# Attention's last steps on VectorE: statistics of the second half before the next layer norm of the first half

## The chip, the cores and the metric

The kernel runs on all 8 cores of one Trainium2 chip. Each core computes one of the 8 batch items (1024 rows of 128 features), and the cores exchange nothing. The metric is device time in microseconds of the slowest core. A core has five engines with queues of their own: TensorE (PE; its weight loads are shown apart as PEld), VectorE (DVE), ScalarE (ACT), GpSimd (POOL) and SyncE (SP, which issues the DMAs). Every engine works its queue in order; engines wait for one another through semaphores.

## The reference

Four blocks follow one another. Each normalises `x` over its features, applies a ReLU, computes something from the result and adds that to `x`:

```
h = relu(layernorm(x));  x = x + L0(h, adj)    # chunked attention, 4 heads, then a layer norm of its own
h = relu(layernorm(x));  x = x + L1(h, adj)    # graph attention, elu
h = relu(layernorm(x));  x = x + L2(h, adj)    # graph attention
h = relu(layernorm(x));  x = x + L3(h, adj)    # two dense layers with graph attention
```

What matters here is the end of L0 and the beginning of L1:

```
out = ctx @ Wo.T + bo + h                      # z
out = (out - mean(out)) * rsqrt(var(out) + eps) * gamma + beta     # L0's own norm
x   = x + out
h   = relu((x - mean(x)) * rsqrt(var(x) + eps))                    # the next norm
Wh  = h @ W;   e = leaky(Wh @ a[:D] + (Wh @ a[D:]).T)              # L1 begins
```

## The kernel before, in words

The 1024 rows of a core lie as 8 tiles of 128 rows on the 128 partitions. Attention works through them in pieces of 512, 256 and 256 rows. So three groups of tiles come out of it one after the other: tiles 0 to 3 (the first half), tiles 4 and 5 (called `second` in the code), tiles 6 and 7 (`third`). The pre-norm values of tile t are `z(t)`. For the first half they lie in SBUF and their statistics are long done when this stage begins. For the other two groups they lie in PSUM, written by TensorE at L1036 (`second`) and by the last matmuls of L1049 (`third`).

For each group VectorE has the same work. `z_norm.vector_statistics` takes mean and variance of z: one BN_STATS per tile (L175), one BN_AGGR per tile (L120), one addition of eps (L124). GpSimd then raises the variances to the power -1/2 (L137, `gpsimd_rstd`); this is the factor. `vector_centre` (L1368) computes (z - mean) * gamma, and `vector_x` (L1379) multiplies that by the factor and adds it to x. After `second` `vector_centre` also waits for its own last tile and signals TensorE that the PSUM bank is free.

The next norm takes the same steps on x: `next_norm.vector_statistics` (L116, L120, L124) on VectorE, then a factor on GpSimd (L137). Then tiles 0 to 5 are normalised on ScalarE: VectorE makes -mean * factor for a whole group in one instruction (L148, `vector_minus_mr`), and ScalarE computes relu(factor * x + that) tile by tile (L154). Tiles 6 and 7 are normalised on VectorE itself (L142, `vector_scale`).

L1, named `gat1`, then begins. TensorE takes the tiles in pairs: it turns a pair's normalised rows (L235), ScalarE copies them out with a ReLU (`gat_hT`, L240), TensorE multiplies them for `gat_s2row` (L247) and for `gat_H` (L258), and ScalarE copies those out (L268, L272). TensorE's queue holds the turns and the L247 products of pairs 0 and 1, their L258 products, 8 dummy transposes (L1735), and only then the turns and products of pairs 2 and 3. VectorE's first step of L1 (`gat_y`, L287) needs `gat_s2row` of all four pairs.

All orders are written out by hand in the code; there is no scheduler. For VectorE it is `vector_tail`, for GpSimd the loop over factors at the end of `gpsimd`.

Of the kernel before, what the change touches and what calls it, by code (L numbers as in the profile page):

```python
# [23 lines left out]
NT = N // P  # L24
# [5 lines left out]
HALF_TILES = HALF // P  # L30
# [862 lines left out]
class Attention:  # L893
# [532 lines left out]
    def vector_tail(self, dve, next_norm):  # L1426


        z_norm = self.z_norm
        second, third = range(HALF_TILES, HALF_TILES + LAST), range(NT - LAST, NT)  # L1430
        job = lambda *j: self.vector_job(dve, j)
        self.vector_add(dve, 2, 2)
        job("sumsT", 4, 0)
        job("R", 2, 3)
        job("R", 3, 0)
        job("R", 3, 1)
        job("R", 4, 0)
        self.vector_add(dve, 2, 3)
        job("R", 4, 1)
        for t in range(HALF_TILES):  # L1440
            self.vector_x(dve, t)
        next_norm.vector_statistics(dve, 0, HALF_TILES)
        z_norm.vector_statistics(dve, second[0], second[-1] + 1)
        next_norm.vector_minus_mr(dve, 0, HALF_TILES)
        for t in second:
            self.vector_centre(dve, t)
        z_norm.vector_statistics(dve, third[0], NT)
        for t in second:
            self.vector_x(dve, t)
        for t in third:  # L1450
            self.vector_centre(dve, t)
        next_norm.vector_statistics(dve, second[0], second[-1] + 1)
        for t in third:
            self.vector_x(dve, t)
        next_norm.vector_statistics(dve, third[0], NT)
        next_norm.vector_minus_mr(dve, second[0], second[-1] + 1)
        for t in third:
            next_norm.vector_scale(dve, t)


    def gpsimd(self, pool, next_norm):
        w = self.w
        pool.memset(w["minus_half"][:], -0.5).then_inc(self.consts_made, 1)
        pool.memset(w["ident_t"][:], 0.0).then_inc(self.consts_made, 1)
        pool.memset(self.hot[:], 0.0).then_inc(self.consts_made, 1)
        pool.memset(w["far"][:], FAR).then_inc(self.consts_made, 1)
        pool.memset(w["lowest"][:], LOWEST_WEIGHT).then_inc(self.consts_made, 1)
        pool.memset(w["minus1"][:], -1.0).then_inc(self.consts_made, 1)
        pool.memset(w["minus_clip"][:], -CLIP).then_inc(self.consts_made, 1)
        pool.wait_ge(self.consts_made, CONSTS)  # L1470
        pool.affine_select(out=w["ident_t"][:], in_=w["ident_t"][:], compare_op=ALU.not_equal, fill=1.0, base=0,
                           pattern=[[-1, P]], channel_multiplier=1).then_inc(w["ident_made"], 1)
        pool.memset(self.hot[:, QC - 1:QC], 1.0).then_inc(self.hot_made, 1)
        for t in (0, HALF_TILES):
            self.norm.gpsimd_rstd(pool, w["minus_half"], t, t + HALF_TILES)
        pool.memset(self.recT[:].rearrange("p a t n -> p (a t n)"), 0.0).then_inc(self.rec_cleared, 1)
        pool.wait_ge(w["ident_made"], 1)
        heads = w["ident"].rearrange("p (h s i) -> p h s i", h=HEADS, s=2)
        for i in range(QC):
            pool.tensor_tensor(self.select[:, i, :].rearrange("p (h d) -> p h d", h=HEADS),  # L1480
                               heads[:, :, 0, i:i + 1].broadcast_to([P, HEADS, D]),
                               heads[:, :, 1, i:i + 1].broadcast_to([P, HEADS, D]), ALU.add).then_inc(self.select_made, 1)
        self.gpsimd_setup(pool)
        second, third = (HALF_TILES, NT - LAST), (NT - LAST, NT)
        for norm, (t0, t1) in ((self.z_norm, (0, HALF_TILES)), (next_norm, (0, HALF_TILES)), (self.z_norm, second),
                               (self.z_norm, third), (next_norm, second), (next_norm, third)):
            norm.gpsimd_rstd(pool, w["minus_half"], t0, t1)

# [318 lines left out]
```

## Time and profile before

| | |
|---|---|
| time, median of 3 runs | 260.77 us (259.54 to 261.09) |
| the profiled execution's own time | 261.11 us |
| its span, first to last instruction, slowest core (core 3) | 259.3 us |
| spans of the eight cores | 254.9 to 259.3 us |
| busy share of the span: PE, PEld | 88%, 67% |
| DVE, ACT, POOL | 74%, 62%, 13% |

The profiled execution is 0.34 us above the median, and 1.8 us of it lie outside the span. A busy share is a mean over stages with different limits, so it doesn't tell what this stage waits for. The stage in question runs from about 88 us to 102 us of core 3's span. Times in the views below are microseconds from the start of the span of the core that is shown.

### The profile page before, as it was taken

To read this page: it belongs to the slowest core of one execution; us is meant where nothing else is said; L and a number is where in the kernel's file an instruction comes from. 1 tells how busy PE (TensorE), PEld (TensorE's weight loads), DVE (VectorE), ACT (ScalarE), POOL (GpSimd) and SP (SyncE) were. 2 spreads that over 40 slices of the span, in tenths; PEclk is the share of its full clock that TensorE was granted. 3 is DMA by queue.
4 is the path that set the end of the run, shared out by engine and by line. 5 is a ranking of instruction groups with operands and counts; after the bars stand their busy time and mean duration, and the time that the engine had idled before them with its cause. 6 is when DMAs were issued, how large, how long until landed. Compare 5 with 4: busy or idle time off the path is not lost.

```text
span 259.3 us, 4734 instructions; the slowest of 8 cores (254.9 to 259.3 us)
## 1 busy us (share of the span) xinstructions
PE 228.5 (88%) x1718; PEld 174.2 (67%) x1718; DVE 192.1 (74%) x491; ACT 160.1 (62%) x279; POOL 32.6 (13%) x66
## 2 busy tenths in 40 slices
PE   6889989999799968898885898999999999779991
PEld 6534323344354947697874797887988888559991
DVE  2798598999998983999775999640495433399975
ACT  2178599777985745586863776634503242559993
POOL 2500600000010041004320024210000000000041
PEclk9999799999999988999999999999899999999999
DMA  6996244000225000000000000000000000000002
GB/s 140 284 312 183 91 152 162 1 3 3 81 83 162 4 0 1 0 3 1 4 0 0 0 3 0 4 0 0 0 3 0 0 3 1 0 0 4 0 3 81
DMA packets 4759, 11.46 MB, mean 44 GB/s; under 512 B 384, under 2 KB 2432, under 8 KB 4608
## 3 DMA queue, kind: packets, MB, share of 16 engines
q1 hardware_dynamic: 4736, 11.16, 14.3%
q8 instruction: 14, 0.23, 0.3%
q14 instruction: 9, 0.07, 0.1%
HBM read 10.63 MB, written 0.52 MB: 43 GB/s over the span
## 4 chain that ended last, share of the span: by engine, by line
PE 36%; DVE 32%; issue 16%; ACT 11%; POOL 2%; DMA 1%; DVEq 0%; ACTq 0%; POOLq 0%; SPq 0%
DVE gat_y L287 9%; PE psum L764 7%; PE psum L1082 5%; DVE gat_t L303 3%; PE psum L1110 3%; PE psum L1105 3%; DVE clip_high L645 3%; ACT att_wt L1167 2%; PE psum L247 2%; DVE att_wt L1279 2%; POOL ln_rstd L137 2%; PE psum L570 2%; DVE ln_stats L116 1%; DMA x<-in_x 1%; PE psum L997 1%
## 5 line engine op out<-in xcount | busy, mean ns | idle before, releaser
L1279 DVE SCALAR_TENSOR_TENSOR att_wt<-att_wt,clip_high 128x1024 f32<-128x1024 f32 x32 | 37.7, 1219 | 5.5 <-ACT att_wt L1167 5.5
L1167 ACT ACTIVATE att_wt<-psum,bounds 128x1024 f32<-128x1024 f32 x32 | 34.0, 1115 | 6.6 <-PE psum L1082 6.4
L473 PE MATMUL psum<-gat_H,gat_prT 128*128 128x128 f32 x256 | 31.9, 278 | 0.1
L450 PE MATMUL psum<-ident,gat_pr 128*128 128x128 f32 x192 | 25.6, 276 | 6.1 <-ACT gat_pr L384 6.1
L473 PEld LDWEIGHTS psum<-gat_H,gat_prT 128*128 128x128 f32 x256 | 29.9, 192 | 0.7 <-ACT gat_prT L391 0.3
L137 POOL TENSOR_TENSOR ln_rstd<-ln_var_eps,minus_half 128x1 f32<-128x1 f32 (+2 forms) x21 | 18.6, 887 | 82.9 <-DVE ln_var_eps L124 82.8
L764 PE MATMUL psum<-fc_H,clip_high 128*128 128x257 f32 x128 | 28.8, 380 | 0.0
L384 ACT ACTIVATE gat_pr<-gat_t,gat_shift 128x1024 f32<-128x1024 f32 x16 | 18.4, 1151 | 15.3 <-DVE gat_shift L307 8.5
L450 PEld LDWEIGHTS psum<-ident,gat_pr 128*128 128x128 f32 x192 | 21.1, 141 | 8.8 <-ACT gat_pr L384 8.6
L764 PEld LDWEIGHTS psum<-fc_H,clip_high 128*128 128x128 f32 x128 | 24.1, 190 | 3.3
L391 ACT ACTIVATE gat_prT<-psum 128x1024 f32<-128x1024 f32 x24 | 24.2, 1009 | 0.0
L287 DVE CUSTOM_DVE_ANT_0 gat_y<-gat_s2row,nbias 128x1024 f32<-128x1024 f32 x16 | 19.4, 1213 | 5.2 <-ACT gat_s2row L268 5.2
L1082 PE MATMUL psum<-att_qT,att_kT 32*128 32x256 f32 (+1 forms) x192 | 18.5, 485 | 2.3 <-ACT att_wt L1167 2.2
L303 DVE SCALAR_TENSOR_TENSOR gat_t<-gat_s2row,gat_H,gat_y 128x1024 f32<-128x1024 f32 x16 | 20.4, 1277 | 0.0
L1110 PE MATMUL psum<-att_wt,att_hot 128*32 128x512 f32 x128 | 17.6, 622 | 0.4 <-ACT att_sums_sb L1176 0.4
L1105 PE MATMUL psum<-att_wt,att_vn 128*32 128x256 f32 (+1 forms) x192 | 17.6, 470 | 0.0
L1082 PEld LDWEIGHTS psum<-att_qT,att_kT 32*128 32x128 f32 x192 | 8.5, 189 | 13.3 <-ACT att_wt L1167 10.4
L710 ACT ACTIVATE fc_ev<-fc_v 128x256 f32<-128x256 f32 x8 | 3.3, 418 | 21.9 <-DVE fc_v L670 21.9
L473 PE MATMUL psum<-hand_H,gat_prT 128*128 128x128 f32 x128 | 15.5, 276 | 0.0
L473 PEld LDWEIGHTS psum<-hand_H,gat_prT 128*128 128x128 f32 x128 | 14.8, 192 | 0.1
L142 DVE TENSOR_SCALAR y<-x,ln_mean_var,ln_rstd 128x128 f32<-128x128 f32 x26 | 8.7, 381 | 6.5 <-POOL ln_rstd L137 6.4
L493 POOL TENSOR_TENSOR gat_part<-gat_rv,fc_o_less 128x128 f32<-128x128 f32 x8 | 3.7, 474 | 70.3 <-DVE gat_t L303 66.5
(170 smaller groups left out, 406.7 us busy)
## 6 DMA issues: line engine op xcount, KB each, us to landing
adj<-in_adjT SPq DMA_DIRECT2D x8, 512.0 KB, 7.4
adj<-in_adj SPq DMA_DIRECT2D x8, 512.0 KB, 3.4
later<-in_later SPq DMA_DIRECT2D x1, 1421.5 KB, 13.9
x<-in_x SPq DMA_DIRECT2D x2, 256.0 KB, 3.7
out_x<-x SPq DMA_DIRECT2D x4, 128.0 KB, 1.8
first<-in_first SPq DMA_DIRECT2D x1, 257.0 KB, 4.7
```

What stands on the lines that cost most here:

```text
L137: pool.tensor_tensor(self.rstd[:, t0:t1], self.var_eps[:, t0:t1], minus_half[:, t0:t1], ALU.pow).then_inc(self.rstd_made, t1 - t0)
L287: dve.tensor_tensor_reduce(self.m["y"][:, t % 2, :], self.s2row[:], self.nbias[:, t, :], 0.25, LOWEST, ALU.subtract, ALU.max, self.u[:, t: ...
L303: dve.scalar_tensor_tensor(out=self.m["t"][:, t % 2, :], in0=self.s2row[:], scalar=self.H[:, t, MINUS_S1:MINUS_S1 + 1], in1=self.m["y"][:, ...
L391: act.activation(self.m["prT"][:, t % 2, :], self.turned(t), ACT.Copy).then_inc(self.prT_made, 1)
L450: last = pe.transpose(self.turned(t)[:, j * P:(j + 1) * P], self.m["pr"][:, t % 3, j * P:(j + 1) * P], self.w["ident"])
L473: last = pe.matmul(self.acc(t), self.m["prT"][:, t % 2, j * P:(j + 1) * P], self.H[:, j, 0:F], start=(j == 0), stop=(j == NT - 1))
L764: last = pe.matmul(self.acc(t), self.prT[:, j, t * P:(t + 1) * P], self.H[:, j, 2:W2 + 3], start=(j == 0), stop=(j == NT - 1))
L1082: last = pe.matmul(self.scores[:, h, s * width:(s + 1) * width], self.qkT["k"][own, c * P:(c + 1) * P], self.qkT["q"][own, start:start + w ...
L1105: pe.matmul(ctx[h * D:(h + 1) * D, cols], self.vn[:, c, h * D:(h + 1) * D], self.wt[:, u % WT_RING, h, cols], start=True, stop=True, tile_ ...
L1110: last = pe.matmul(self.sums[h * D:(h + 1) * D, :], self.hot[:, QC - 1 - i:QC - 1 - i + D], self.wt[:, u % WT_RING, h, :], start=(i == 0), ...
L1167: act.activation(self.wt[:, u % WT_RING, 2 * p:2 * p + 2, :], self.scores[:, 2 * p:2 * p + 2, :], ACT.Exp, bias=self.w["minus_clip"][:], s ...
L1279: dve.scalar_tensor_tensor(out=wt, in0=wt, scalar=LOWEST_WEIGHT, in1=high, op0=ALU.max, op1=ALU.min).then_inc(self.wt_made, 1)
```

## The change

Two lists are put in another order; no instruction is added, removed or altered in shape. On VectorE, after `vector_x` of the first half, the statistics of z for tiles 4 and 5 come before the next norm's statistics of tiles 0 to 3, and the statistics of z for tiles 6 and 7 come right behind these. `vector_minus_mr` of tiles 0 to 3 moves behind `vector_centre` and `vector_x` of tiles 4 and 5. The next norm's statistics of tiles 4 and 5 move behind `vector_x` of tiles 6 and 7. On GpSimd the factor of z for tiles 4 and 5 comes before the next norm's factor of tiles 0 to 3.

```
         for t in range(HALF_TILES):
             self.vector_x(dve, t)
+        z_norm.vector_statistics(dve, second[0], second[-1] + 1)
         next_norm.vector_statistics(dve, 0, HALF_TILES)
-        z_norm.vector_statistics(dve, second[0], second[-1] + 1)
-        next_norm.vector_minus_mr(dve, 0, HALF_TILES)
+        z_norm.vector_statistics(dve, third[0], NT)
         for t in second:
             self.vector_centre(dve, t)
-        z_norm.vector_statistics(dve, third[0], NT)
         for t in second:
             self.vector_x(dve, t)
+        next_norm.vector_minus_mr(dve, 0, HALF_TILES)
         for t in third:
             self.vector_centre(dve, t)
-        next_norm.vector_statistics(dve, second[0], second[-1] + 1)
         for t in third:
             self.vector_x(dve, t)
+        next_norm.vector_statistics(dve, second[0], second[-1] + 1)
         next_norm.vector_statistics(dve, third[0], NT)
...
-        for norm, (t0, t1) in ((self.z_norm, (0, HALF_TILES)), (next_norm, (0, HALF_TILES)), (self.z_norm, second),
+        for norm, (t0, t1) in ((self.z_norm, (0, HALF_TILES)), (self.z_norm, second), (next_norm, (0, HALF_TILES)),
                                (self.z_norm, third), (next_norm, second), (next_norm, third)):
```

VectorE before, from behind `vector_x` of tiles 0 to 3 to L148 of the same tiles (`att_z` is attention's own norm, `ln1` the next one; x4 are tiles 0 to 3, the first x2 of a step is tiles 4 and 5, the next x2 tiles 6 and 7):

```order
L116 BN_STATS ln1_stats<-x 128x6 x4
L120 BN_AGGR ln1_mean_var<-ln1_stats 128x2 x4
L124 TENSOR_SCALAR ln1_var_eps<-ln1_mean_var 128x4
L175 BN_STATS att_z_stats<-psum 128x6 x2
L120 BN_AGGR att_z_mean_var<-att_z_stats 128x2 x2
L124 TENSOR_SCALAR att_z_var_eps<-att_z_mean_var 128x2
L148 SCALAR_TENSOR_TENSOR ln1_minus_mean_rstd<-ln1_mean_var,ln1_rstd 128x4
```

Behind the last of these rows stand the five that now come ahead of it: centre of tiles 4 and 5, the three of z's statistics of tiles 6 and 7, and x of tiles 4 and 5. VectorE with the change, from the same place up to the same L148:

```order
L175 BN_STATS att_z_stats<-psum 128x6 x2
L120 BN_AGGR att_z_mean_var<-att_z_stats 128x2 x2
L124 TENSOR_SCALAR att_z_var_eps<-att_z_mean_var 128x2
L116 BN_STATS ln1_stats<-x 128x6 x4
L120 BN_AGGR ln1_mean_var<-ln1_stats 128x2 x4
L124 TENSOR_SCALAR ln1_var_eps<-ln1_mean_var 128x4
L175 BN_STATS att_z_stats<-psum 128x6 x2
L120 BN_AGGR att_z_mean_var<-att_z_stats 128x2 x2
L124 TENSOR_SCALAR att_z_var_eps<-att_z_mean_var 128x2
L1368 SCALAR_TENSOR_TENSOR att_hb<-psum,att_z_mean_var,later 128x128 x2
L1379 SCALAR_TENSOR_TENSOR x<-att_hb,att_z_rstd,att_xb 128x128 x2
L148 SCALAR_TENSOR_TENSOR ln1_minus_mean_rstd<-ln1_mean_var,ln1_rstd 128x4
```

Ahead of L148 there were 6 rows and are now 11, and the 3 of tiles 4 and 5 that lead them have changed places with the next norm's 3.

GpSimd, the piece of its queue that differs (L137 makes factors; 128x4 is tiles 0 to 3, `ln_rstd` the next norm's):

```order
 L1503 COPY later<-att_setup 128x2 x2
 L137 TENSOR_TENSOR att_z_rstd<-att_z_var_eps,minus_half 128x4
+L137 TENSOR_TENSOR att_z_rstd<-att_z_var_eps,minus_half 128x2
 L137 TENSOR_TENSOR ln_rstd<-ln_var_eps,minus_half 128x4
-L137 TENSOR_TENSOR att_z_rstd<-att_z_var_eps,minus_half 128x2 x2
+L137 TENSOR_TENSOR att_z_rstd<-att_z_var_eps,minus_half 128x2
 L137 TENSOR_TENSOR ln_rstd<-ln_var_eps,minus_half 128x2 x2
```

One factor, that of z for tiles 4 and 5, moves ahead of the next norm's factor of tiles 0 to 3. The queues of TensorE, ScalarE and SyncE stay as they were.

## Rows read from the trace of the kernel before

**Rows 1.** Chain that ended last, core 3: start us, us, what

```profile
90.73 1.02 POOL ln_rstd L137
...
92.04 1.65 ACT y L154 x4
...
99.44 0.23 PE psum L235 x2
...
101.71 0.04 DVE gat_y L287
```

**Rows 2.** Timeline of VectorE, core 3: start us, us, instruction [idle before <-releaser]

```profile
88.12 1.13 DVE L1379 SCALAR_TENSOR_TENSOR x<-att_hb,att_z_rstd,att_xb 128x128 f32<-128x128 f32 x4
89.16 0.86 DVE L116 BATCH_NORM_STATS2 ln_stats<-x 128x6 f32<-128x128 f32 x4
...
90.49 0.49 DVE L175 BATCH_NORM_STATS2 att_z_stats<-psum 128x6 f32<-128x128 f32 x2
...
91.30 0.17 DVE L124 TENSOR_SCALAR att_z_var_eps<-att_z_mean_var 128x2 f32<-128x2 f32 x1
91.84 0.16 DVE L148 SCALAR_TENSOR_TENSOR ln_minus_mean_rstd<-ln_mean_var,ln_rstd 128x4 f32<-128x4 f32 x1 [0.37 <-POOL ln_rstd L137]
91.92 0.60 DVE L1368 SCALAR_TENSOR_TENSOR att_hb<-psum,att_z_mean_var,later 128x128 f32<-128x128 f32 x2
92.67 0.50 DVE L175 BATCH_NORM_STATS2 att_z_stats<-psum 128x6 f32<-128x128 f32 x2
...
93.62 0.61 DVE L1379 SCALAR_TENSOR_TENSOR x<-att_hb,att_z_rstd,att_xb 128x128 f32<-128x128 f32 x2
94.15 0.60 DVE L1368 SCALAR_TENSOR_TENSOR att_hb<-psum,att_z_mean_var,later 128x128 f32<-128x128 f32 x2
...
97.05 0.16 DVE L148 SCALAR_TENSOR_TENSOR ln_minus_mean_rstd<-ln_mean_var,ln_rstd 128x2 f32<-128x2 f32 x1
97.98 0.60 DVE L142 TENSOR_SCALAR y<-x,ln_mean_var,ln_rstd 128x128 f32<-128x128 f32 x2 [0.77 <-POOL ln_rstd L137]
```

**Rows 3.** Timeline of TensorE, core 3

```profile
88.12 1.06 PE L1036 MATMUL psum<-later,att_total 128*128 128x128 f32 x8
...
93.07 0.41 PE L235 MATMUL psum<-ident,y 128*128 128x128 f32 x2 [1.23 <-ACT y L154]
...
96.48 1.95 PE L258 MATMUL psum<-later,gat_hT 128*128 128x131 f32 x8
```

**Rows 4.** Stretches of core 3: us, busy per engine (instructions), granted clock, DMA share, GB/s

```profile
93.00:94.00 1.00, 0.41 (x2) 0.20 (x2) 0.89 (x6) 0.96 (x3) 0.20 (x1) 1.00 0.00 0
...
96.00:97.00 1.00, 1.00 (x5) 0.86 (x4) 0.89 (x6) 0.28 (x1) 0.52 (x1) 0.50 0.00 0
```

**Rows 5.** Timeline of VectorE, core 1

```profile
89.93 0.16 DVE L148 SCALAR_TENSOR_TENSOR ln_minus_mean_rstd<-ln_mean_var,ln_rstd 128x4 f32<-128x4 f32 x1 [0.37 <-POOL ln_rstd L137]
...
98.80 1.23 DVE L287 CUSTOM_DVE_ANT_0 gat_y<-gat_s2row,nbias 128x1024 f32<-128x1024 f32 x1 [2.12 <-ACT gat_s2row L268]
```

**Rows 6.** Timeline of TensorE, core 1

```profile
94.08 1.06 PE L258 MATMUL psum<-later,gat_hT 128*128 128x131 f32 x8
...
96.27 0.90 PE L235 MATMUL psum<-ident,y 128*128 128x128 f32 x4 [0.26 <-ACT y L154]
```

**Rows 7.** Stretch of core 1, columns as in rows 4

```profile
95.00:96.00 1.00, 1.00 (x10) 0.77 (x8) 0.27 (x2) 0.66 (x2) 0.66 (x2) 1.00 0.00 0
```

**Rows 8.** Timeline of VectorE, core 4

```profile
90.13 0.16 DVE L148 SCALAR_TENSOR_TENSOR ln_minus_mean_rstd<-ln_mean_var,ln_rstd 128x4 f32<-128x4 f32 x1 [0.37 <-POOL ln_rstd L137]
...
101.20 1.23 DVE L287 CUSTOM_DVE_ANT_0 gat_y<-gat_s2row,nbias 128x1024 f32<-128x1024 f32 x1 [4.32 <-ACT gat_s2row L268]
```

**Rows 9.** Stretches of core 4, columns as in rows 4

```profile
94.00:95.00 1.00, 1.00 (x4) 0.82 (x5) 1.00 (x6) 0.00 (x0) 0.73 (x1) 0.50 0.00 0
...
98.00:99.00 1.00, 1.00 (x6) 0.87 (x5) 0.00 (x0) 0.12 (x1) 0.00 (x0) 0.50 0.00 0
```

**Rows 10.** Spans and granted clock by core

```profile
core 1: 254.9 us, clock 0.994
...
core 4: 257.3 us, clock 0.986
```

More of the change, by code:

```diff
@@ L1441, in vector_tail @@
             self.vector_x(dve, t)
+        z_norm.vector_statistics(dve, second[0], second[-1] + 1)
         next_norm.vector_statistics(dve, 0, HALF_TILES)
-        z_norm.vector_statistics(dve, second[0], second[-1] + 1)
-        next_norm.vector_minus_mr(dve, 0, HALF_TILES)
+        z_norm.vector_statistics(dve, third[0], NT)
         for t in second:
             self.vector_centre(dve, t)
-        z_norm.vector_statistics(dve, third[0], NT)
         for t in second:
             self.vector_x(dve, t)
+        next_norm.vector_minus_mr(dve, 0, HALF_TILES)
         for t in third:
             self.vector_centre(dve, t)
-        next_norm.vector_statistics(dve, second[0], second[-1] + 1)
         for t in third:
             self.vector_x(dve, t)
+        next_norm.vector_statistics(dve, second[0], second[-1] + 1)
         next_norm.vector_statistics(dve, third[0], NT)
@@ L1484, in gpsimd @@
         second, third = (HALF_TILES, NT - LAST), (NT - LAST, NT)
-        for norm, (t0, t1) in ((self.z_norm, (0, HALF_TILES)), (next_norm, (0, HALF_TILES)), (self.z_norm, second),
+        for norm, (t0, t1) in ((self.z_norm, (0, HALF_TILES)), (self.z_norm, second), (next_norm, (0, HALF_TILES)),
                                (self.z_norm, third), (next_norm, second), (next_norm, third)):
```

## The prediction

> **What bounds the kernel here.** The stage is short, so I read its chain of waits first. It runs through the first half of the tiles: GpSimd makes the next norm's factor of tiles 0 to 3 at 90.73 us, ScalarE normalises those tiles from 92.04, TensorE turns the last two pairs at 99.44, and VectorE's `gat_y` begins L1 at 101.71 [rows 1]. Neither tiles 4 to 7 nor their statistics stand in it. The reader is to see there that TensorE reaches the turns of the last pairs late, because its queue holds the products of the first two pairs ahead of them.
>
> VectorE's timeline, read next, gives the length of every step that is moved, and shows that L148 of tiles 0 to 3 had waited 0.37 us for GpSimd's factor when it ran at 91.84 [rows 2]. TensorE's timeline shows it idle for 1.23 us until ScalarE had normalised the first pair, and its first turn at 93.07 [rows 3].
>
> Does a delay at `gat_y` reach the end? Cores 1 and 4 answer that. Core 4 starts `gat_y` at 101.20 and core 1 at 98.80, 2.40 us apart [rows 5, 8]. Their spans are 257.3 and 254.9 us, again 2.4 us apart [rows 10]. A delay there is paid in full.
>
> Last, the granted clock of TensorE. On core 3 it stands at 1.00 (2.4 GHz) at 93 us and at 0.50 (1.2 GHz) at 96 us, although the engine is fully busy by then; before it fell, TensorE had paused for 1.23 us and then worked in short bursts [rows 3, 4]. Core 1 keeps 2.4 GHz in the answering stretch [rows 7]; core 4 stands at 1.2 GHz at 94 us and still at 98 us [rows 9]. From L148 to `gat_y` core 1 takes 98.80 - 89.93 = 8.87 us, core 3 takes 101.71 - 91.84 = 9.87 us, core 4 takes 101.20 - 90.13 = 11.07 us [rows 2, 1, 5, 8]. The same instructions cost 1.00 us more with core 3's low stretch and 2.20 us more with core 4's.
>
> **The change, step by step (core 3, times from start to start [rows 2]).** Nothing is added or removed, so the sum is one of order.
>
> - z's statistics of tiles 4 and 5 now follow `vector_x`. VectorE is free at 89.16. Their values come from TensorE's L1036, which ends at 88.12 + 1.06 = 89.18 [rows 3], so they start at about 89.2: 0.05 us are lost. The block takes 91.30 - 90.49 = 0.81 us to its last step and 0.08 us for that, 0.89 us. It ends at 90.10. The 0.08 is the step from L148 to L1368, 91.84 to 91.92.
> - The next norm's statistics of tiles 0 to 3 took 90.49 - 89.16 = 1.33 us and now end at 91.43.
> - z's statistics of tiles 6 and 7 took 93.62 - 92.67 = 0.95 us: to 92.38.
> - Centre of tiles 4 and 5 took 92.67 - 91.92 = 0.75 us, with its wait for its own last tile: to 93.13.
> - x of tiles 4 and 5 took 94.15 - 93.62 = 0.53 us: to 93.66. GpSimd made its factor long before: it starts right behind the block that ended at 90.10.
> - L148 of tiles 0 to 3 now runs at 93.66, not at 91.84: **1.82 us later**. In short, 0.95 + 0.75 + 0.53 = 2.23 us have come ahead of it, and its wait of some 0.4 us for the factor is gone. GpSimd's swap is hidden: the factor started 90.73 - 89.16 = 1.57 us after the statistics began and took 1.02 us [rows 1, 2], so it is now ready at 90.10 + 1.57 + 1.02 = 92.69, about 1 us before L148 wants it. Were that cover gone, the swap would cost one factor of two tiles, for which VectorE waited 0.77 us at 97.98.
> - What follows: centre of tiles 6 and 7 up to L148 of tiles 4 and 5 took 97.05 - 94.15 = 2.90 us, and it is the same work in another order. From 93.74 it ends at 96.64, so the second half is ready **0.4 us earlier**. That is worth nothing: in TensorE's queue its turns stand behind the first half's products, which now begin 1.82 us later.
> - Who waits for L148: ScalarE's queue is empty ahead of the six normalised tiles, and its copies for TensorE stand behind them, so ScalarE, TensorE and `gat_y` all move by 1.82 us. On a core whose clock stays up the loss is smaller: there the turn of pair 2 had waited 0.26 us for ScalarE [rows 6], a wait that the earlier second half removes, so 1.56 us.
>
> The other cost is TensorE's clock. The pause ahead of its first turn grows from 1.23 to 1.23 + 1.82 = 3.05 us, and the work behind it starts in the same short bursts. No row shows this stage with such a pause. The bounds: if the clock stayed at 2.4 GHz, core 3 would gain the 1.00 us that it now loses against core 1. If one more group of the size of L258 ran at 1.2 GHz than on core 4, it would cost 1.95 - 1.06 = 0.89 us more [rows 3, 6] than core 4's 2.20. I take core 4's price: after a longer pause the long low stretch is the nearer row, because the busy work that goes before a rise starts 1.82 us later too. That adds 2.20 - 1.00 = 1.20 us.
>
> The sum: 1.82 + 1.20 = **3.0 us**. The profiled execution took 261.11 us, hence 264.1; it stood 0.34 us above the median of 260.77, so against the median of the runs the forecast is **263.8 us**. A difference of about 1%, 2.6 us, is what a measurement of this kernel can tell from none.
>
> **Rivals.**
>
> 1. *Only the order costs (chance 0.27).* The low stretch keeps core 3's length and moves along. For it: the bursts are the same and only start later. Against it: the longer pause, and core 4, whose clock stayed low for longer in the old order already [rows 9]. It gives 260.77 + 1.8 = 262.6 us, within 1%.
> 2. *A still longer low stretch (0.10).* The first turns and products run at 1.2 GHz as well: 1.82 + 1.20 + 0.89 = 3.9 us, 264.7 us. The core that ends last decides the time, which speaks for it.
> 3. *The clock stays up (0.07).* As on core 1: 1.56 - 1.00 = 0.56 us, 261.3 us. Against it: on core 3 the clock fell after a pause of 1.23 us and short bursts alone [rows 3, 4]. The Trainium skill (TensorE: Matmul & The Clock Gate, HAM oscillation) puts such falls down to idle gaps of TensorE, as a rule on the length of the gap; the new pause of 3.05 us stays below the length that it warns of. By that rule the clock doesn't fall and the sum is this rival's; the trace does not agree, since on core 3 a gap of 1.23 us sufficed.
> 4. *The second half is what ends last (0.04).* This is the way to no loss. The place is TensorE's turn of pairs 2 and 3: if it waited for tiles 4 to 7, the 0.4 us by which they come earlier would be gained, 260.4 us. It decides only if the products of the first half were done by the time tiles 6 and 7 are normalised. On core 1 TensorE did wait 0.26 us for tiles 4 and 5 [rows 6]. Against it: on core 3 the chain reaches those turns at 99.44 from TensorE's own work, while tiles 6 and 7 were normalised by 97.98 + 0.60 = 98.58 [rows 1, 2], and the change widens that by 1.82 + 0.4 us.
>
> That the change doesn't do what it says is no rival: the orders are written by hand and the listed rows show them moved.
>
> **How the numbers follow.** The forecast has 0.52. The runs spread from 259.54 to 261.09 us, so each case has some 0.7 us on either side. The range goes from rival 1 less that, 262.6 - 0.7 = 261.9, to rival 2 with a little, 265.1 us. It leaves out rivals 3 and 4 (0.11) and the tails of the others (some 0.08). Slower by over 1% is above 263.4 us: about 0.73 of the forecast's 0.52, rival 2 whole and a tenth of rival 1, together 0.51. Faster by over 1% (below 258.2 us) is left 0.02, and 0.47 falls within 1%.
>
> **What would show it.** On VectorE: from x of tiles 0 to 3 to L148 of the same tiles 5.5 us, where 91.84 - 88.12 = 3.72 us stood; L148 without a wait for GpSimd; from there to L148 of tiles 4 and 5 about 3.0 us, where 5.2 stood. On TensorE: an idle time of about 3 us ahead of the first turn, and a granted clock of 0.50 through the L258 products and the dummy transposes on most cores. From L148 to `gat_y` 9.9 us would speak for rival 1, 11 us for the forecast, 12 us for rival 2, 8.6 us for rival 3. The forecast is wrong if L148 moves by less than 1.5 us, if the clock stays up on the core that ends last, or if the time that `gat_y` loses is given back later in L1.

## The result, and the profile after

The changed kernel takes 263.47 us (median of 4 runs, 262.51 to 264.11), the kernel before 260.86 us (4 runs, 259.54 to 261.09). The ratio is 1.0108 with a 95% interval of 1.0062 to 1.0154: 1.1% slower, or 2.6 us. The forecast was 263.8 us, against the median of 260.77 us known then. The profiled execution took 263.55 us; its slowest core is now core 1, with a span of 261.8 us. Some executions of some kernels ran some per cent longer, with a lower granted clock on one half of the chip; the medians and ratios below leave these out.

The chain that ended last, core 1 of the changed kernel (start us, us, what):

```profile
92.80 0.35 DVE x L1379
93.14 0.08 DVE ln_minus_mean_rstd L148
93.25 1.65 ACT y L154 x4
...
95.22 1.22 PE psum L247 x2
...
98.56 1.75 PE psum L258 x8
100.31 1.48 PE psum L1735 x8
101.79 0.23 PE psum L235 x2
...
104.06 0.04 DVE gat_y L287
```

It still runs through the first half of the tiles, as in [rows 1]. What has changed is the link ahead of ScalarE: L148 no longer follows GpSimd's factor but VectorE's own x of tiles 4 and 5. Behind it stand the L258 products and the dummy transposes. On TensorE's timeline the products take 1.95 us here, where core 1 took 1.06 us before at 2.4 GHz [rows 6].

VectorE's timeline, core 1 of the changed kernel, which answers to [rows 2]:

```profile
87.47 1.13 DVE L1379 SCALAR_TENSOR_TENSOR x<-att_hb,att_z_rstd,att_xb 128x128 f32<-128x128 f32 x4
88.57 0.49 DVE L175 BATCH_NORM_STATS2 att_z_stats<-psum 128x6 f32<-128x128 f32 x2
...
89.46 0.86 DVE L116 BATCH_NORM_STATS2 ln_stats<-x 128x6 f32<-128x128 f32 x4
...
90.79 0.49 DVE L175 BATCH_NORM_STATS2 att_z_stats<-psum 128x6 f32<-128x128 f32 x2
...
91.68 0.60 DVE L1368 SCALAR_TENSOR_TENSOR att_hb<-psum,att_z_mean_var,later 128x128 f32<-128x128 f32 x2
92.53 0.61 DVE L1379 SCALAR_TENSOR_TENSOR x<-att_hb,att_z_rstd,att_xb 128x128 f32<-128x128 f32 x2 [0.24 <-DVE att_hb L1368]
93.06 0.15 DVE L148 SCALAR_TENSOR_TENSOR ln_minus_mean_rstd<-ln_mean_var,ln_rstd 128x4 f32<-128x4 f32 x1
...
96.09 0.16 DVE L148 SCALAR_TENSOR_TENSOR ln_minus_mean_rstd<-ln_mean_var,ln_rstd 128x2 f32<-128x2 f32 x1
...
104.06 1.23 DVE L287 CUSTOM_DVE_ANT_0 gat_y<-gat_s2row,nbias 128x1024 f32<-128x1024 f32 x1 [6.56 <-ACT gat_s2row L268]
```

From x to L148 of tiles 0 to 3 it is 93.06 - 87.47 = 5.59 us, where 3.72 us stood: 1.87 us later. L148 shows no wait. From there to L148 of tiles 4 and 5 it is 3.03 us, where 5.21 us stood, so the second half is ready 0.3 us earlier counted from x. From L148 to `gat_y` it is 11.00 us.

ScalarE, the same core, shows what became of the second half. L148 of tiles 4 and 5 ran at 96.09, but ScalarE's queue holds the copies of pair 1 ahead of them, and these waited for TensorE. So those tiles were normalised at 98.88:

```profile
98.60 0.39 ACT L268 ACTIVATE gat_s2row<-psum 128x256 f32<-128x256 f32 x1 [1.31 <-PE psum L247]
98.88 0.87 ACT L154 ACTIVATE y<-x,ln_minus_mean_rstd,ln_rstd 128x128 f32<-128x128 f32 x2
```

GpSimd, the same core: the two factors have changed places, and the next norm's ends at 91.03 + 1.01 = 92.04, 1 us ahead of L148.

```profile
89.70 0.69 POOL L137 TENSOR_TENSOR att_z_rstd<-att_z_var_eps,minus_half 128x2 f32<-128x2 f32 x1 [13.88 <-DVE att_z_var_eps L124]
91.03 1.01 POOL L137 TENSOR_TENSOR ln_rstd<-ln_var_eps,minus_half 128x4 f32<-128x4 f32 x1 [0.64 <-DVE ln_var_eps L124]
```

TensorE on core 1 of the changed kernel, then stretches of it (columns as in [rows 4]; the last but two is the granted clock):

```profile
94.27 0.41 PE L235 MATMUL psum<-ident,y 128*128 128x128 f32 x2 [3.08 <-ACT y L154]
...
98.35 1.95 PE L258 MATMUL psum<-later,gat_hT 128*128 128x131 f32 x8
```

```profile
94.00:95.00 1.00, 0.41 (x2) 0.20 (x2) 0.89 (x6) 1.00 (x4) 0.00 (x0) 0.79 0.00 0
...
96.00:97.00 1.00, 0.87 (x4) 0.27 (x2) 0.28 (x3) 0.48 (x2) 0.76 (x2) 0.50 0.00 0
...
100.00:101.00 1.00, 1.00 (x7) 1.00 (x7) 0.00 (x0) 0.41 (x2) 0.00 (x0) 0.50 0.00 0
101.00:102.00 1.00, 1.00 (x9) 0.98 (x7) 0.00 (x0) 0.00 (x0) 0.00 (x0) 0.79 0.00 0
```

The pause is 3.08 us, where 1.23 us stood [rows 3]. The clock falls just behind the first turn and is back only during 101 us, so all the products of the first half and most of the dummies ran at 1.2 GHz. Core 5 of the same execution is the exception. Its pause is as long, but the clock falls later, 1.2 us behind its first turn, and is back during 97 us:

```profile
92.78 0.41 PE L235 MATMUL psum<-ident,y 128*128 128x128 f32 x2 [3.08 <-ACT y L154]
```

```profile
93.00:94.00 1.00, 0.47 (x3) 0.28 (x2) 0.89 (x7) 0.67 (x3) 0.20 (x1) 0.99 0.00 0
94.00:95.00 1.00, 1.00 (x4) 0.47 (x3) 0.59 (x5) 0.23 (x1) 0.82 (x2) 0.50 0.00 0
...
97.00:98.00 1.00, 1.00 (x9) 1.00 (x8) 0.00 (x0) 1.00 (x4) 0.00 (x0) 0.81 0.00 0
```

Two distances describe the stage on every core: from x of tiles 0 to 3 to their L148, and from L148 to `gat_y`. They are read from VectorE's timelines of the eight cores of each profiled execution, and stand here with the pause of TensorE ahead of the first turn (us; the second distance as mean and range over the cores). The ratio of a kernel is to the kernel before as it was timed beside it:

| kernel | ratio to before, 95% interval | x to L148 | pause | L148 to gat_y |
|---|---|---|---|---|
| before | 1 | 3.73 | 1.2 | 9.82 (8.87 to 11.07) |
| changed | 1.0108, 1.0062 to 1.0154 | 5.60 | 3.1 | 10.88 (9.65 to 11.28) |
| fill_after | 0.9992, 0.9976 to 1.0007 | 5.59 | 0.35 | 8.35 (8.34 to 8.35) |
| fill_before | 0.9965, 0.9952 to 0.9979 | 3.73 | 0.24 | 8.87 (8.86 to 8.87) |
| no_dummies_before | 1.0011, 0.9998 to 1.0023 | 3.73 | 2.1 | 9.82 (8.86 to 11.32) |
| delay_only | 1.0125, 1.0107 to 1.0142 | 5.54 | 3.0 | 10.90 (10.64 to 11.29) |
| early_L148 | 1.0077, 1.0053 to 1.0101 | 4.68 | 2.2 | 10.61 (8.35 to 11.33) |
| pause16_after | 1.0039, 1.0020 to 1.0059 | 5.59 | 1.3 | 8.96 (8.35 to 10.03) |
| pause25_after | 1.0013, 0.9999 to 1.0028 | 5.59 | 0.35 | 8.56 (8.34 to 10.02) |
| bursts_after | 1.0040, 1.0021 to 1.0059 | 5.59 | 3.1 | 9.42 (9.20 to 10.51) |
| delay_half | 1.0064, 1.0041 to 1.0087 | 4.67 | 2.2 | 10.44 (9.65 to 11.16) |
| no_dummies_after | 1.0115, 1.0089 to 1.0142 | 5.59 | 3.95 | 10.83 (10.35 to 11.32) |

The change adds 5.60 - 3.73 = 1.87 us by order and 10.88 - 9.82 = 1.06 us behind L148, 2.9 us up to `gat_y`. The kernels from the third row on are the experiments.

### The profile page after: what moved, and what is told of

Its sections match the earlier page's. It is cut to its first block, busy times and chain, and to the rows that moved or that the text cites. A ratio compares the mean times of both kernels' runs of the same rounds, so it can differ in the third digit from the quotient of the medians.

```text
span 261.8 us, 4734 instructions; the slowest of 8 cores (257.2 to 261.8 us)
## 1 busy us (share of the span) xinstructions
PE 230.9 (88%) x1718; PEld 177.6 (68%) x1718; DVE 192.1 (73%) x491; ACT 160.2 (61%) x279; POOL 32.5 (12%) x66
## 3 DMA queue, kind: packets, MB, share of 16 engines
q1 hardware_dynamic: 4736, 11.16, 14.1%
## 4 chain that ended last, share of the span: by engine, by line
PE 38%; DVE 32%; issue 16%; ACT 11%; POOL 1%; DVEq 0%; ACTq 0%; POOLq 0%
DVE gat_y L287 9%; PE psum L764 7%; PE psum L1082 5%; DVE gat_t L303 3%; PE psum L1110 3%; PE psum L1105 3%; DVE clip_high L645 3%; ACT att_wt L1167 2%; PE psum L247 2%; PE psum L1122 2%; DVE att_wt L1279 2%; PE psum L570 2%; PE psum L623 1%; PE psum L997 1%; ACT fc_o1T L578 1%
## 5 line engine op out<-in xcount | busy, mean ns | idle before, releaser
L450 PE MATMUL psum<-ident,gat_pr 128*128 128x128 f32 x192 | 26.3, 281 | 4.7 <-ACT gat_pr L384 4.7
L137 POOL TENSOR_TENSOR ln_rstd<-ln_var_eps,minus_half 128x1 f32<-128x1 f32 (+2 forms) x21 | 18.6, 886 | 72.9 <-DVE ln_var_eps L124 72.8
L450 PEld LDWEIGHTS psum<-ident,gat_pr 128*128 128x128 f32 x192 | 22.0, 144 | 6.6 <-ACT gat_pr L384 6.6
```

Source lines behind the costliest of these rows:

```text
L137: pool.tensor_tensor(self.rstd[:, t0:t1], self.var_eps[:, t0:t1], minus_half[:, t0:t1], ALU.pow).then_inc(self.rstd_made, t1 - t0)
L450: last = pe.transpose(self.turned(t)[:, j * P:(j + 1) * P], self.m["pr"][:, t % 3, j * P:(j + 1) * P], self.w["ident"])
```

## The experiments

### Is the 1.06 us behind L148 the clock?

`fill_after` keeps the change and gives TensorE dummy transposes where it would pause:

```
-        for _ in range(WARM):
+        for _ in range(WARM + 25):
             pe.transpose(self.psum[:, 7, 0:P], self.w["ident"], self.w["ident"])
...
             for p in range(2):
                 gat1.tensor_turn(pe, p)
+                for _ in range(3):
+                    pe.transpose(psum[:, 7, 0:P], w["ident"], w["ident"])
                 gat1.tensor_s2(pe, p)
```

> The changed kernel with 25 more dummy transposes on TensorE in its pause of 3.07 us ahead of L1's first turn, and 3 more behind the turns of pair 0 and of pair 1 (waits of 0.5 us each); VectorE, GpSimd and ScalarE keep the change's order. Theory, two costs: the change loses 1.86 us by its order (from x of tiles 0 to 3 to L148 of the same tiles 5.58 us instead of 3.72) and some 1 us by a longer stretch at 1.2 GHz (from L148 to gat_y 10.9 us on average over the cores instead of 9.8). If that is so, the clock stays at 1.00 from here to gat_y on most cores, L148 to gat_y takes 8.7 to 9.0 us, the 5.58 us stay, and the time falls from 263.5 to about 261.7 us (ratio to before 1.003). Rival, order alone: the longer way from L148 to gat_y is queueing behind the changed order and not the clock; then it stays near 10.9 us and the time at 263.5 us (1.010).

Measured: 260.44 us. VectorE and TensorE on its core 3, and a stretch of that core:

```profile
93.88 0.16 DVE L148 SCALAR_TENSOR_TENSOR ln_minus_mean_rstd<-ln_mean_var,ln_rstd 128x4 f32<-128x4 f32 x1
...
102.23 1.23 DVE L287 CUSTOM_DVE_ANT_0 gat_y<-gat_s2row,nbias 128x1024 f32<-128x1024 f32 x1 [3.90 <-ACT gat_s2row L268]
```

```profile
90.98 3.77 PE L1159 MATMUL psum<-ident 128*128 128x128 f32 x33
95.10 0.41 PE L235 MATMUL psum<-ident,y 128*128 128x128 f32 x2 [0.35 <-ACT y L154]
...
98.03 1.06 PE L258 MATMUL psum<-later,gat_hT 128*128 128x131 f32 x8
98.92 1.04 PE L1737 MATMUL psum<-ident 128*128 128x128 f32 x8
99.79 0.60 PE L235 MATMUL psum<-ident,y 128*128 128x128 f32 x4
```

```profile
96.00:97.00 1.00, 0.96 (x6) 0.86 (x7) 0.82 (x6) 0.22 (x1) 0.70 (x2) 1.00 0.00 0
```

The order is the changed one, the first turn still waits for ScalarE, but the clock stays at 1.00 and L258 takes 1.06 us instead of 1.95. L148 to `gat_y` is 8.34 or 8.35 us on all eight cores. Apart from the dummies themselves nothing but TensorE's clock differs from the changed kernel, so what lies above 8.35 us there, 2.53 us on average, is the clock's. The rival (order alone) falls. The time came out 1.3 us below the 261.7 us expected; some 0.5 us of that is the shorter way (8.35 us, where 8.7 to 9.0 had been put down), the rest is spoken of at the end of the part on the prediction.

`fill_before` does the same to the kernel before (`WARM + 9`, and 3 behind each of the first two turns).

> The kernel before with 9 more dummy transposes in its pause of 1.23 us and 3 more behind each of the first two turns; nothing else is touched. Theory, two costs: before the change the low stretch cost 0.95 us on average over the cores (9.82 us from L148 to gat_y against 8.87 on core 1, whose clock stayed up). With the pause filled every core takes about 8.9 us, and the time is 259.6 to 260.0 us (ratio 0.996). Rival, order alone: the dummies change nothing that is waited for, 260.9 us, L148 to gat_y 9.8 us on average; or they get in the way of the first turn and cost some tenths.

Measured: 259.78 us, within the 259.6 to 260.0 us expected and faster than both kernels. VectorE and TensorE on its core 1:

```profile
90.38 0.16 DVE L148 SCALAR_TENSOR_TENSOR ln_minus_mean_rstd<-ln_mean_var,ln_rstd 128x4 f32<-128x4 f32 x1 [0.37 <-POOL ln_rstd L137]
...
99.25 1.23 DVE L287 CUSTOM_DVE_ANT_0 gat_y<-gat_s2row,nbias 128x1024 f32<-128x1024 f32 x1 [2.12 <-ACT gat_s2row L268]
```

```profile
95.43 1.04 PE L1737 MATMUL psum<-ident 128*128 128x128 f32 x8
96.72 0.90 PE L235 MATMUL psum<-ident,y 128*128 128x128 f32 x4 [0.26 <-ACT y L154]
```

All cores now show the 8.87 us that core 1 alone had shown before the change [rows 5], so the kernel before lost 0.95 us to the clock here, as a mean over the cores. The two filled kernels also give the order's price with the clock out of the way: x to `gat_y` is 5.59 + 8.35 = 13.94 us against 3.73 + 8.87 = 12.60 us. That is 1.34 us and not 1.86, because with the clock up the turns of pairs 2 and 3 wait for the second half, and the change brings that half earlier: in `fill_before` they start 96.72 - 95.43 = 1.29 us behind the first of the dummies ahead of them, in `fill_after`, where they wait for nothing, 99.79 - 98.92 = 0.87 us. So the 2.93 us that the change adds up to `gat_y` can be split another way: 1.34 us are what the order costs with the clock up, and the clock's own price has grown from 0.95 to 2.53 us.

### Is the second half's earliness worth anything with the clock as it is?

`delay_only` moves L148 as far as the change does, but with additions that nobody reads, in the old order. The second half then comes later, not earlier:

```
         z_norm.vector_statistics(dve, second[0], second[-1] + 1)
+        for i, n in enumerate((4, 4, 4, 3)):
+            dve.tensor_tensor(self.spare[:, i, 0:n, :], self.xb[:, 0:n, :], self.xb[:, HALF_TILES:HALF_TILES + n, :], ALU.add)
         next_norm.vector_minus_mr(dve, 0, HALF_TILES)
```

> The kernel before in its own order, with four additions on VectorE that nobody reads (three of 128x512, one of 128x384) ahead of L148 of tiles 0 to 3, so that L148 and everything behind it on VectorE run about 1.85 us later, tiles 4 to 7 among it. Theory, the first half alone sets the end: the 0.4 us or so by which the change has tiles 4 to 7 ready earlier is worth nothing, so this kernel is as slow as the changed one, 263.0 to 263.9 us (1.008 to 1.012), with x to L148 near 5.6 us and L148 to gat_y near 10.9 us. Rival, the second half matters: here it comes some 2.2 us later than in the changed kernel, so the kernel is slower than the changed one by 1 us or more, 264.5 us and above.

Measured: 263.99 us. VectorE on its slowest core, core 2:

```profile
91.36 2.36 DVE L1446 TENSOR_TENSOR att_spare<-att_xb 128x512 f32<-128x512 f32 x4
93.63 0.16 DVE L148 SCALAR_TENSOR_TENSOR ln_minus_mean_rstd<-ln_mean_var,ln_rstd 128x4 f32<-128x4 f32 x1
...
98.84 0.16 DVE L148 SCALAR_TENSOR_TENSOR ln_minus_mean_rstd<-ln_mean_var,ln_rstd 128x2 f32<-128x2 f32 x1
...
104.42 1.23 DVE L287 CUSTOM_DVE_ANT_0 gat_y<-gat_s2row,nbias 128x1024 f32<-128x1024 f32 x1 [4.05 <-ACT gat_s2row L268]
```

L148 of tiles 4 and 5 runs 5.21 us behind the first one, 2.2 us later than with the change, and L148 to `gat_y` is 10.90 us, as with the change (10.88). The time lies 0.1 us above the expected 263.0 to 263.9 us, and its interval overlaps the changed kernel's. It reaches to just below the rival's 264.5 us; the distances exclude that rival, since x to `gat_y` would have to be 1 us longer than with the change and is 5.54 + 10.90 = 16.44 us against 16.48 us. Delaying L148 by useless work costs what the change costs; the second half, early or late, counts for nothing while the clock is low.

### Is it the place of L148?

`early_L148` undoes one part of the change: `next_norm.vector_minus_mr(dve, 0, HALF_TILES)` stands right behind z's statistics of tiles 6 and 7, ahead of centre and x of tiles 4 and 5.

> The changed kernel with one part undone: L148 of tiles 0 to 3 stands ahead of centre and x of tiles 4 and 5 again, right behind z's statistics of tiles 6 and 7. Theory, the place of L148 is the change's cost: from x of tiles 0 to 3 to L148 of the same tiles 4.7 us (3.73 before, 5.60 with the change; it waits for GpSimd's factor, which comes 0.95 us later than before), a pause of TensorE of about 2.2 us, and, since the kernel before without its dummies had a pause of 2.1 us at no loss, L148 to gat_y no longer than before, 9.3 to 9.8 us. Time 261.3 to 262.0 us (ratio 1.002 to 1.005). Rival, the reordered statistics are what costs: then the time stays near 263.5 us (1.010) although L148 stands early.

Measured: 263.03 us, 1 us above what was expected. VectorE and TensorE on its core 7, the slowest:

```profile
92.61 0.16 DVE L148 SCALAR_TENSOR_TENSOR ln_minus_mean_rstd<-ln_mean_var,ln_rstd 128x4 f32<-128x4 f32 x1 [0.37 <-POOL ln_rstd L137]
...
103.94 1.22 DVE L287 CUSTOM_DVE_ANT_0 gat_y<-gat_s2row,nbias 128x1024 f32<-128x1024 f32 x1 [5.50 <-ACT gat_s2row L268]
```

```profile
93.83 0.41 PE L235 MATMUL psum<-ident,y 128*128 128x128 f32 x2 [2.17 <-ACT y L154]
...
97.87 1.95 PE L258 MATMUL psum<-later,gat_hT 128*128 128x131 f32 x8
```

L148 came at 4.68 us behind x, as expected: 0.95 us later than before the change, half of the 1.87 us. But L148 to `gat_y` was 10.61 us on average, where 9.3 to 9.8 us had been expected; 0.79 of the 1.06 us stayed. The interval reaches the rival's 1.010, so the time alone doesn't exclude that the reordered statistics cost it; `delay_half` below answers that. The pause is as long as in `no_dummies_before`, which lost nothing. That put the idea in doubt that the length of the pause alone sets the clock's price.

### Is it the length of the pause?

`no_dummies_before` had already spoken against it. It drops the loop of 8 dummies at the end of attention's queue from the kernel before.

> The kernel before without the 8 dummy transposes at the end of attention's queue on TensorE: the pause ahead of the first turn grows from 1.23 to some 2.2 us, while VectorE's order and the time of L148 stay (3.72 us behind x). Theory, two costs: a longer pause alone makes the stretch at 1.2 GHz longer or come earlier; L148 to gat_y takes 10.3 to 11 us on average instead of 9.8, the time is 261.4 to 262 us (ratio 1.002 to 1.005), with no instruction on the path moved. Rival, order alone: 9.8 us and 260.9 us, no difference.

Measured: 261.01 us; its interval includes 1. TensorE on its core 2:

```profile
91.00 0.41 PE L235 MATMUL psum<-ident,y 128*128 128x128 f32 x2 [2.09 <-ACT y L154]
...
93.70 1.22 PE L247 MATMUL psum<-gat_hT,s_wide 128*128 128x256 f32 x2 [0.47 <-ACT gat_hT L240]
```

The pause grew to 2.1 us, and L148 to `gat_y` stayed at 9.82 us. The expectation (10.3 to 11 us) was wrong. The same pause stands in `early_L148`, with 0.8 us more from L148 to `gat_y`. `no_dummies_after` takes the dummies from the changed kernel:

> The changed kernel without the 8 dummy transposes at the end of attention's queue on TensorE: its pause grows from 3.08 to some 4.0 us, L148 stays at 5.6 us behind x. Theory, lateness (the moment of the fall counted from x and the place of the first turns decide, not the length of the pause): no loss, as without the dummies in the kernel before, L148 to gat_y 10.7 to 11.1 us, time 263.3 to 263.8 us (ratio 1.010 to 1.011). Rival, the pause's length decides: 11.3 us and more from L148 to gat_y, 264.1 us and above (1.0125).

Measured: 263.72 us, 10.83 us from L148 to `gat_y`, with a pause of 3.95 us. By the distance, lateness holds and the longer pause costs nothing; the time alone would not decide, its interval reaches past 264.1 us. `delay_half` takes shorter spare additions, `enumerate((4, 4, 1))`, so that L148 is as late as in `early_L148` with nothing reordered:

> The kernel before in its own order with three additions on VectorE that nobody reads (two of 128x512, one of 128x128) ahead of L148 of tiles 0 to 3: L148 and everything behind it come about 0.95 us later, as L148 does in the version with L148 early again, but with nothing reordered. The question is why that version lost 0.8 us more between L148 and gat_y than the kernel before, although the kernel before without its dummies had the same pause (2.1 us) at no loss. Theory, lateness: what the clock costs depends on how late the first turns come, counted from x, since the clock falls 6 to 8 us behind x in every version; then x to L148 is 4.7 us, L148 to gat_y 10.6 to 11.2 us on average, the time 263.0 to 263.8 us (ratio 1.008 to 1.011). Rival, the reordered statistics cost it: L148 to gat_y 9.8 us as before, time 261.8 us (1.0035).

Measured: 262.33 us, 10.44 us from L148 to `gat_y`. Both lie between the two expectations. The distance is closer to lateness (10.6 to 11.2) than to the rival (9.8), and the rival's ratio of 1.0035 lies below the interval (from 1.0041). So the loss of `early_L148` is mostly lateness, not its order. The last 0.2 us can't be told: the distance is a mean over eight cores from 9.65 to 11.16 us, and the profiled execution was the fastest of this kernel (261.37 us).

What the rows show is this. In the eight kernels whose pause was left open, the clock, where it falls, does so between 5.6 and 8.8 us behind x, whether the first turn stands at about 5.0 (before), 5.9 (`early_L148`, `delay_half`) or 6.8 us (changed). The later the first turn, the more of the first half's work lies behind the fall, and the more often the granted clock stays at 0.50 for about 7 us, as on core 1 of the changed kernel above, and not for about 3, as on its core 5. One core of eight shows the long stretch before the change, six in `early_L148`, four in `delay_half`, seven in the changed kernel. In the seven of these kernels that also leave the waits behind the turns open, the stretch is long on 35 cores and short on 18 (on three the clock stayed up). On 34 of the 35 the clock had fallen ahead of the first turn or at most 1.0 us behind it; on all 18 it fell at least 1.2 us behind it. The one exception is core 4 of the kernel before, 1.8 us behind.

### Pause or bursts?

Two halves of `fill_after`. `pause25_after` has the 25 dummies in the pause and none behind the turns, `bursts_after` the 3 behind each turn and the pause open; `pause16_after` has 16 in the pause.

> As the filled changed kernel, but with the 25 dummies in the pause alone, none behind the turns. Theory, the pause is what lets the clock fall: granted clock 1.00 up to gat_y on nearly all cores, L148 to gat_y 8.4 to 8.7 us, 260.4 to 260.8 us (ratio 0.999 to 1.000), no difference to the version that is filled everywhere. Rival, the short bursts behind the first turns do it: the clock falls all the same, L148 to gat_y 9.5 us and more, 261.5 us and above.

Measured: 261.45 us. Seven cores show 8.34 to 8.36 us, one 10.02 us, where the clock fell to 0.50 at 96 us. The distance agrees with the pause. The time does not: it is 0.65 us above the expected 260.8 us, next to the rival's 261.5 us. The interval (0.9999 to 1.0028) overlaps that of `fill_after` (up to 1.0007).

> The changed kernel with 16 more dummy transposes at the end of attention's queue on TensorE, which bring its pause from 3.08 back to some 1.3 us; L148 stays late (5.6 us), the waits behind the turns stay open. Theory, the length of the pause decides the low stretch: L148 to gat_y falls from 10.9 to 9.2 to 9.5 us (8.35 us with the clock up, and the 0.95 us that a pause of 1.2 us cost before), time about 261.5 us (ratio 1.0025). Rival, it is the late work itself and the pause has no part: 10.9 us, 263.5 us.

Measured: 261.83 us and 8.96 us: five cores at 8.35 us, three at 9.9 to 10.0 us. The distance is even shorter than expected, the time 0.3 us longer. This limits what was said of lateness: the first turn is as late as with the change (6.8 us behind x), and yet the clock stayed up on five cores and fell on three only 8.9 to 9.7 us behind x. So 16 dummies in the pause gave 1.92 us back at `gat_y`, while the 8 dummies ahead of them, taken out, had cost nothing. Neither the length of the pause nor the lateness of the turn alone gives the clock's price, and no run here separates a shorter pause from dense work that goes on for longer.

> The other half: the changed kernel with its pause of 3.08 us left open and 3 dummies behind the turns of pair 0 and of pair 1. Theory, the pause decides: the clock falls on nearly every core, L148 to gat_y stays at 10 us or above, 262.4 to 263.5 us (ratio 1.006 to 1.010). Rival, the bursts decide: 8.4 to 9 us, about 260.7 us.

Measured: 261.55 us and 9.42 us, between the two expectations. TensorE on core 1 and two stretches of it:

```profile
93.41 0.63 PE L235 MATMUL psum<-ident,y 128*128 128x128 f32 x2 [3.08 <-ACT y L154]
...
97.27 1.06 PE L258 MATMUL psum<-later,gat_hT 128*128 128x131 f32 x8
```

```profile
93.00:94.00 1.00, 0.59 (x3) 0.62 (x4) 1.00 (x6) 1.00 (x3) 0.00 (x0) 0.73 0.00 0
...
96.00:97.00 1.00, 1.00 (x5) 0.76 (x4) 0.60 (x2) 0.55 (x2) 0.06 (x1) 0.57 0.03 8
```

Here the clock falls on every core (none is at 8.35 us), but on seven of them it is back before L258, as on core 1 by 97 us. On core 0 it fell 0.9 us ahead of the first turn and stayed low for about 7 us (10.51 us from L148 to `gat_y`). So each rival had a part of it. With the pause open the clock fell on all eight cores, with the pause filled (`pause25_after`) on one; with the pause open and the waits behind the first turns filled, TensorE was busy from its first turn on, and the clock was back in time for L258 on seven cores, where the changed kernel shows that on none.

## Why the prediction was right, and where it was not

The time (263.47 us against 263.8, with 261.9 to 265.1 as the range) and the side were right, by the path that was forecast.

- **L148 1.82 us later**: 1.87 us on core 1, and 5.60 - 3.73 = 1.87 us over all cores. The sum of steps held, down to GpSimd's hidden swap: L148 shows no wait. One reading beside it was wrong without weight in the sum: ScalarE's copies of pairs 0 and 1 stand behind the first four normalised tiles, not behind all six.
- **The second half 0.4 us earlier, worth nothing**: it is 0.3 us earlier (3.73 + 5.21 = 8.94 us behind x before, 5.60 + 3.03 = 8.63 us now). With the clock low it is worth nothing: `delay_only` costs the same without it. The reason given, TensorE's queue, is a part of it; ScalarE's queue held tiles 4 and 5 back as well (98.88, where their L148 had run at 96.09). With the clock up it is worth 0.52 us (8.87 to 8.35 us) and not the 0.26 us that was put down. The wait of 0.26 us that the row shows is only what is left behind the end of the dummies; from start to start the turns came 1.29 - 0.87 = 0.42 us later for it.
- **A delay at `gat_y` is paid in full**: 2.9 us at `gat_y` as a mean, 2.6 us in the medians. On the cores that end last, core 3 before and core 1 now, x to `gat_y` grew from 13.59 to 16.59 us, by 3.00 us, and the way from `gat_y` to the end stayed, 157.6 and 157.7 us. Their spans differ by 2.5 us since core 1 reached x 0.65 us earlier than core 3 had.
- **The clock, 1.20 us on the core that ends last**: 11.00 us on core 1 against 9.87 us on core 3 before, 1.13 us; 1.06 us as a mean over the cores. Core 1 shows nearly the 11.07 us of core 4, whose price was taken. That the clock and not the queueing made it is shown by `fill_after`. The size was right, the reason only in part, and that the two met is partly luck. The step "after a longer pause the long low stretch is the nearer row" took the pause's length for the cause. `no_dummies_before` and `no_dummies_after` lengthened it by 0.9 us at no loss. Core 4, too, had no longer a pause than the others (1.23 us), and is the one core whose stretch was long though the clock fell late. Where no dummies are added, what goes with the long stretch is that the first turns come later, against a fall that does not come later with them. `pause16_after` shows that this is not the whole either, and why the stretch lasts 3 or 7 us stays open.
- **Rivals**: the one of the order alone (L148 to `gat_y` 9.9 us) and the one of a clock that stays up (8.6 us) are out with 10.88 us. The rule of the Trainium skill that stood beside the latter (TensorE: Matmul & The Clock Gate, HAM oscillation), on idle gaps, has its limits here: the clock fell on seven of eight cores behind a pause of 1.23 us before the change.

What the distances leave out lies behind `gat_y` and ahead of x. `fill_after` reaches `gat_y` 1.34 us later than `fill_before`, yet by the ratios its time is only 0.7 us longer. In every profiled execution the clock of some cores falls to 1.2 GHz again near 180 us. The way from `gat_y` to the end is 157.3 to 158.5 us on these cores and 155.8 to 156.6 us on the others. Of the cores that end last, that of `fill_before` (core 1) has this fall and takes 158.2 us, that of `fill_after` (core 3) hasn't and takes 156.0 us, but it reached x at 88.30 us and the other at 86.65 us.

The later fall befell three cores in the profile before, seven in the changed kernel's, three in `fill_after`'s and five in `fill_before`'s. Counted over all twelve profiled executions it stands on 34 of the 36 cores with the long low stretch in this stage, on 14 of the 29 with the short one and on 11 of the 31 whose clock stayed up. So the change may have a part in it; that the one brings the other was not tried. It hardly shows in the time here, since the core that ended last had the later fall before the change already. `fill_before` is the best of these kernels: 0.9965 of the time before, 0.9952 to 0.9979.

## What to carry to other kernels

When a statistic or factor is moved ahead "to be ready earlier", find the instruction whose result the next engine waits for, and count what has come in front of that one; here 2.2 us of the second half's work came in front of L148, and the second half was not what anyone waited for. A stage whose engines hand short pieces to one another can pay a late start twice, as here: once as the delay itself, and once through TensorE's clock, which stayed at 1.2 GHz through the dense work behind it on seven of eight cores. Dummies in nearly all of TensorE's waits gave that second part back (2.5 us at `gat_y` in the changed kernel, 0.95 us in the kernel before). Filling a part only is uncertain: the 8 dummies that shorten a pause of 2.1 to 1.2 us gave nothing that could be measured, 16 more in the late kernel gave 1.9 us.

## What the runs showed of the hardware that was not expected

The clock's fall stood at 5.6 to 8.8 us behind x in the eight kernels with an open pause, whether the first turn came 5.0 or 6.8 us behind x. In the seven of them that leave the waits behind the turns open as well, a fall ahead of the first turn or up to 1.0 us behind it went with about 7 us at 1.2 GHz (34 of 35 such stretches), a later one with about 3 us (all 18). A pause lengthened from 1.2 to 2.1 us by taking dummies out at its front changed nothing measurable (1.0011, 0.9998 to 1.0023).

The same instructions in the same order took 9.65 us from L148 to `gat_y` on core 5 and 11.28 us on core 3 of one execution of the changed kernel, with pauses of 3.08 us on both. What differs is how long the granted clock stood at 0.50, about 3 us on the one and about 7 us on the other. With TensorE kept busy (`fill_after`, `fill_before`), all eight cores of an execution agree within 0.01 us.

Cores of one execution differ in clock elsewhere too. Of `fill_before`, with 8.86 or 8.87 us from L148 to `gat_y` on every core, these are the spans and mean granted clocks of two cores. Core 1's clock stood at 0.50 for about 7 us from 135 us and for about 3 us near 180 us, where core 4's stood at 1.00. Its span is 2.2 us longer, nearly all of it behind `gat_y` (158.2 against 155.9 us). Of the two falls the later costs more: core 3 with the earlier alone takes 156.5 us from `gat_y` to the end, core 5 with the later alone 157.5 us.

```profile
core 1: 257.5 us, clock 0.974
...
core 4: 255.3 us, clock 1.000
```
